# A node-and-expert kernel whose last layer norm is applied behind the products that read it

**Trace summary.** One profiled execution on the slowest core, in us unless ns is written; L12 is line 12 of the kernel. 1 busy time (PEld: TensorE's weight loads), 2 busy tenths in 40 slices (PEclk: granted clock), 3 DMA queues, 4 the chain that ended last, 5 costly groups with the idle time before them and its releaser, 6 DMA issues.

```text
span 249.5 us, 4313 instructions
## 1 busy us (share of the span) xinstructions
PE 227.9 (91%) x1864; PEld 129.4 (52%) x1864; DVE 75.8 (30%) x191; ACT 35.7 (14%) x86; POOL 24.4 (10%) x51
## 2 busy tenths in 40 slices
PE   0888999999999999795999998999899999999995
PEld 0544545445445444443777653444345665667873
DVE  4815152232232221424301035000324334113542
ACT  2011100200200210212231000000013343000012
POOL 2624111201201210002000000000000000000200
PEclk9999999999999999999799999999999999999999
DMA  7989999999999999999999999999999999100000
GB/s 247 419 326 426 421 421 421 424 424 421 422 418 423 424 421 424 424 421 423 426 421 419 415 421 423 424 417 421 399 416 421 424 420 414 65 4 0 3 0 32
DMA packets 13395, 88.14 MB, mean 353 GB/s; under 512 B 2112, under 2 KB 2752, under 8 KB 4800
## 3 DMA queue, kind: packets, MB, share of 16 engines
q1 hardware_dynamic: 12512, 87.20, 84.5%
q10 hardware_dynamic: 864, 0.66, 0.8%
HBM read 87.66 MB, written 0.20 MB: 352 GB/s over the span
## 4 chain that ended last, share of the span: by engine, by line
PE 76%; DMA 9%; DVE 5%; SPq 5%; issue 2%; ACT 1%; POOL 1%; DVEq 0%; ACTq 0%; POOLq 0%
PE ACC L402 60%; PE T L402 8%; DMA ring<-in_Wm 6%; SPq L294 4%; PE SM L402 4%; DMA ring<-in_ef 2%; PE T L429 2%; POOL pout L348 1%; DVE cols L965 1%; PE T L793 1%; DVE stat L940 1%; ACT cols L1308 0%; PE T L596 0%; PE T L799 0%; PE T L677 0%
## 5 line engine op out<-in xcount | busy, mean ns | idle before, releaser
L402 PE MATMUL ACC<-ring,cols 128*64 128x384 f32 (+3 forms) x576 | 62.6, 392 | 2.0 <-ACT cols L1308 0.8
L402 PEld LDWEIGHTS ACC<-ring,cols 128*64 128x64 f32 (+1 forms) x576 | 30.9, 128 | 27.8 <-issue 16.9
L402 PE MATMUL ACC<-ring,big 128*32 128x192 f32 (+1 forms) x336 | 32.2, 395 | 1.5 <-DVE big L1147 1.0
L402 PE MATMUL ACC<-ring,comb 128*64 128x384 f32 (+1 forms) x208 | 31.9, 456 | 0.0
L348 POOL TENSOR_TENSOR pout<-pin,nhalf 128x1 f32<-128x1 f32 x10 | 7.0, 705 | 191.9 <-DVE pin L949 159.5
L402 PE MATMUL ACC<-bias,ident 128*64 128x384 f32 (+4 forms) x142 | 25.5, 425 | 0.0
L402 PEld LDWEIGHTS ACC<-ring,big 128*32 128x32 f32 (+1 forms) x336 | 16.4, 121 | 16.3 <-issue 13.6
L402 PEld LDWEIGHTS ACC<-ring,comb 128*64 128x64 f32 x208 | 14.3, 137 | 14.5 <-issue 11.8
L402 PEld LDWEIGHTS ACC<-bias,ident 128*64 128x64 f32 (+2 forms) x142 | 9.5, 134 | 7.5 <-issue 5.8
L402 PE MATMUL ACC<-big,to_dst 128*64 128x384 f32 x64 | 12.3, 499 | 0.1
L1264 ACT ACTIVATE cols<-T 128x128 f32<-128x128 f32 x10 | 2.8, 278 | 64.0 <-PE T L429 57.9
(11 more groups left out here) (242 smaller groups left out, 223.8 us busy)
## 6 DMA issues: line engine op xcount, KB each, us to landing
ring<-in_fc SPq DMA_DIRECT2D x16, 1152.0 KB, 24.8
ring<-in_Wt SPq DMA_DIRECT2D x11, 1152.0 KB, 22.0
ring<-in_W1a SPq DMA_DIRECT2D x6, 1152.0 KB, 30.3
ring<-in_W1b SPq DMA_DIRECT2D x6, 1152.0 KB, 28.9
ring<-in_W SPq DMA_DIRECT2D x6, 1152.0 KB, 29.6
ring<-in_Wm SPq DMA_DIRECT2D x4, 1152.0 KB, 19.5
ring<-in_Wg SPq DMA_DIRECT2D x4, 1152.0 KB, 19.8
ring<-in_w SPq DMA_DIRECT2D x4, 768.0 KB, 26.9
```

What stands on the lines that cost most here:

```text
L402: return nc.tensor.matmul(o, lhsT, rhs, start=start, stop=stop)
```

**Old kernel.**

| what | value |
|---|---|
| median of 3 runs | 251.81 us (251.6 to 252.04) |
| profiled execution, its own time | 251.25 us |
| its span in the trace | 249.5 us |
| mean granted clock | 0.993 |
| PE busy | 227.9 us (91%) |
| DVE busy | 75.8 us (30%) |
| ACT busy | 35.7 us (14%) |
| POOL busy | 24.4 us (10%) |
| HBM traffic | 87.66 MB read, 352 GB/s over the span |

**Reference program.**

```python
x = x + _L1_gnn_ref(_layernorm(x), ...)     # ends in a layer norm "go" with ln_g, ln_b
xt = _layernorm(x)                          # "f1": the last normalisation, no gain or bias
x_enc = xt @ enc_w + enc_b                  # (64, 64)
route_prob = softmax(x_enc @ sw_w + sw_b)   # (64, 8)
routes, onehot = argmax(route_prob), one_hot(argmax(route_prob))
h = gelu(einsum('td,edr->ter', xt, w1) + b1)          # 8 experts of 64
out = einsum('ter,erd->td', h * onehot, w2) + onehot @ b2
return x + out * max(route_prob)
```

**Modification.** The transposition, the encoder's product and the first expert product take `x3` itself. With mean m and root r, `((x3 - m) r) @ W` is `(x3 @ W) r - m r colsum(W)`. GpSimd adds up the six row blocks of `w1` and `encw`, TensorE adds over the partitions with a column of -0.5, and DVE applies r and the mean (times 2, for the half) behind the products.

```diff
@@ -208,12 +208,17 @@
         msg = big[:, 0:MSGS * D].rearrange("p (k c) -> p k c", k=MSGS)
 
         combine_w = edges2[:, :, :, :].rearrange("p j q n -> p (j q n)")[:, 0:2 * SB * P].rearrange("p (q k n) -> p q k n", q=2, k=SB)
+        w1_sum = big[:, 3072:3072 + X * R]
         dispatch_w = sb("dispatch_w", [P, P])
         soft = sb("soft", [P, N])
         soft2 = sb("soft2", [P, 1 + SB, P])
+        enc_sum = soft
         mx = sb("mx", [P, HJ])
         ssum = sb("ssum", [P, HJ])
         rsum = sb("rsum", [P, HJ])
+        enc_mean = ssum[0:R, 0:1]
+        lg_bias, lg_mean = sb("lg_bias", [P, X]), sb("lg_mean", [P, X])
+        hid_bias, hid_in = row[:, 0:4 * R], keep[:, 0:4 * R]
         enc_t = sb("enc_t", [R, 2, N])
         lg = sb("lg", [P, X])
         route_e = sb("route_e", [P, X])
@@ -254,6 +259,8 @@
         typed_ready, typesel_ready = sem("typed_ready"), sem("typesel_ready")
         pair_turned, pq_left, pq_round, pq_rest = (sem(n) for n in ("pair_turned", "pq_left", "pq_round", "pq_rest"))
         tail_bias = sem("tail_bias")
+        tail_sums, enc_mean_made, enc_mean_kept, tail_rows_made, hid_ready = (sem(n) for n in (
+            "tail_sums", "enc_mean_made", "enc_mean_kept", "tail_rows_made", "hid_ready"))
         left_made, left_ready, left_turned, left_cols = (sem(n) for n in ("left_made", "left_ready", "left_turned", "left_cols"))
         right_ready, right_turned, right_cols = (sem(n) for n in ("right_ready", "right_turned", "right_cols"))
         pair_ready, gathered_left, gathered_right, msg_act, msg_dve, scattered = sem("pair_ready"), sem("gathered_left"), sem("gathered_right"), sem("msg_act"), sem("msg_dve"), sem("scattered")
@@ -392,8 +399,23 @@
             pool.wait_ge(gate_red, TE // 2)
             link(nc.gpsimd.memset(combine_w, 0.0))
             done(nc.gpsimd.memset(probs, 0.0))
-            for name in POWERS[POWERS.index("f0"):]:
+            for name in ("f0", "tok", "g1"):
                 power(name)
+            k = LOAD["w1", 1]
+            pool.wait_ge(arrived[k % RING], 16 * sum(LOADS[m] not in BY_CHUNK for m in range(k % RING, k + 1, RING)))
+            pool.wait_ge(arrived[(k - 1) % RING], 16 * sum(LOADS[m] not in BY_CHUNK for m in range((k - 1) % RING, k, RING)))
+            pool.wait_ge(scattered, TE)
+            w1 = [slot("w1", i // 3)[:, i % 3 * X * R:(i % 3 + 1) * X * R] for i in range(NI)]
+            link(nc.gpsimd.tensor_tensor(w1_sum, w1[0], w1[1], ALU.add))
+            for i in range(2, NI):
+                link(nc.gpsimd.tensor_tensor(w1_sum, w1_sum, w1[i], ALU.add))
+            pool.wait_ge(encw_in, 16)
+            link(nc.gpsimd.tensor_tensor(enc_sum[:, :], encw[:, 0, :], encw[:, 1, :], ALU.add))
+            for i in range(2, NI - 1):
+                link(nc.gpsimd.tensor_tensor(enc_sum[:, :], enc_sum[:, :], encw[:, i, :], ALU.add))
+            nc.gpsimd.tensor_tensor(enc_sum[:, :], enc_sum[:, :], encw[:, NI - 1, :], ALU.add).then_inc(tail_sums, 1)
+            power("go")
+            power("f1")
 
 
         @block.tensor
@@ -838,12 +860,16 @@
                     if side == 0:
                         last.then_inc(left_made, 1)
 
+            def half_sum(n):
+
+                return nhalf[:, 0:1].to_broadcast([P, n])
+
+            pe.wait_ge(tail_sums, 1)
             for side in range(2):
-                if side == 1:
-                    pe.wait_ge(left_used, 1)
                 for h in range(2):
-                    c0 = h * 4 * R + side * 2 * R
-                    mm(ACC[2 * side][h * N:(h + 1) * N, 0:2 * R], pick(ROW_FFN1), bias[:, c0:c0 + 2 * R], True, False)
+                    c0, o = h * 4 * R + side * 2 * R, side * 2 * R
+                    mm(ACC[1][h * N:(h + 1) * N, o:o + 2 * R], half_sum(N), w1_sum[:, c0:c0 + 2 * R])
+                    mm(ACC[1][h * N:(h + 1) * N, 4 * R + o:4 * R + o + 2 * R], pick(ROW_FFN1), bias[:, c0:c0 + 2 * R])
 
             def keep_warm(n):
 
@@ -851,12 +877,15 @@
                     mm(T[0][:, 0:P], ident[:, :], ident[:, :])
 
             combine("go", 2)
-            keep_warm(11)
-
-
+            mm(T[2][0:R, 0:1], enc_sum[:, :], nhalf[:, :]).then_inc(enc_mean_made, 1)
+            keep_warm(2)
+            pe.wait_ge(sww_in, 16)
+            pe.wait_ge(enc_mean_kept, 1)
+            mm(T[2][:, X:2 * X], colp[0:R, C_ENCB:C_ENCB + 1].to_broadcast([R, P]), sww[:, :])
+            mm(T[2][:, 0:X], enc_mean.to_broadcast([R, P]), sww[:, :]).then_inc(tail_rows_made, 1)
+            keep_warm(5)
+            turn("x3", x3)
             combine("f1")
-            keep_warm(7)
-            turn("x3", row)
             pe.wait_ge(encw_in, 16)
             pe.wait_ge(cols_a, at(TURNS, "x3"))
             pe.wait_ge(cols_b, at(TURNS, "x3"))
@@ -875,18 +904,12 @@
                         ready("w1", i // 3)
                     if side == 0 and i == 3:
                         pe.wait_ge(enc_ready, 1)
-                        pe.wait_ge(sww_in, 16)
                         mm(T[2][:, 0:X], enc_t[:, :, :], sww[:, :]).then_inc(route_made, 1)
-                    if side == 1 and i == 4:
-
-                        pe.wait_ge(route_ready, 1)
-                        nc.tensor.transpose(ACC[3][:, 0:N], route_pad[:, :], ident[0:N, 0:N]).then_inc(route_turned, 1)
-                        exp_turn(0)
                     w = slot("w1", i // 3).rearrange("p (i c) -> p i c", i=3)
                     for h in range(2):
                         c0 = h * 4 * R + side * 2 * R
                         last = mm(ACC[2 * side][h * N:(h + 1) * N, 0:2 * R], cols[:, i, :], w[:, i % 3, c0:c0 + 2 * R],
-                                  False, i == NI - 1)
+                                  i == 0, i == NI - 1)
                     if side == 1 and i % 3 == 2:
                         last.then_inc(ring_used, 1)
                 if side == 0:
@@ -908,6 +931,9 @@
                 return last
 
 
+            pe.wait_ge(route_ready, 1)
+            nc.tensor.transpose(ACC[3][:, 0:N], route_pad[:, :], ident[0:N, 0:N]).then_inc(route_turned, 1)
+            exp_turn(0)
             pe.wait_ge(exp_cols, 1)
             ready("w2", 0)
             exp_product(0, 0)
@@ -1207,21 +1233,44 @@
             dve.wait_ge(ring_used, used("Wout"))
             link(v.tensor_tensor(tmp[:, LEFT:HALF], acc[1][:, 0:HALF - LEFT], keep[:, LEFT:HALF], ALU.add))
             moments("go", tmp[:, LEFT:HALF], 1)
+            dve.wait_ge(enc_mean_made, 1)
+            v.tensor_copy(enc_mean, T[2][0:R, 0:1]).then_inc(enc_mean_kept, 1)
             ko = COMBINES.index("go")
             link(v.scalar_tensor_tensor(out=hrow[:, :], in0=tmp[:, :], scalar=mv[:, ko, 0:1], in1=rows4[:, 1, :],
                                         op0=ALU.subtract, op1=ALU.mult))
-            link(v.scalar_tensor_tensor(out=x3[:, :], in0=hrow[:, :], scalar=root("go"), in1=x2[:, :],
+            v.scalar_tensor_tensor(out=x3[:, :], in0=hrow[:, :], scalar=root("go"), in1=x2[:, :],
+                                   op0=ALU.mult, op1=ALU.add).then_inc(rows_ready, 1)
+            dve.wait_ge(rows_ready, at(ROWS, "x3"))
+
+            kf = COMBINES.index("f1")
+            v.bn_stats(stat6[:, 0:6], x3[:, :]).then_inc(stats_ready, 1)
+            collect("x3")
+            dve.wait_ge(tail_rows_made, 1)
+            v.tensor_copy(lg_mean[:, :], T[2][:, 0:X])
+            link(v.tensor_tensor(lg_bias[:, :], T[2][:, X:2 * X], tail[:, 0:X], ALU.add))
+            dve.wait_ge(combined, kf + 1)
+            link(v.bn_aggr(mv[:, kf, :], SM[:, 0:12]))
+            qf = POWERS.index("f1")
+            v.tensor_scalar(pin[:, qf:qf + 1], mv[:, kf, 1:2], EPS, None, ALU.add).then_inc(power_asked, 1)
+            dve.wait_ge(enc_made, 1)
+            v.tensor_copy(enc_t[:, :, :], ACC[3][0:R, 0:N].unsqueeze(1).to_broadcast([R, 2, N])).then_inc(enc_ready, 1)
+            r = root("f1")
+
+            link(v.tensor_scalar(small[:, 0:1], mv[:, kf, 0:1], r, 2.0, ALU.mult, ALU.mult))
+            link(v.scalar_tensor_tensor(out=lg_bias[:, :], in0=lg_mean[:, :], scalar=small[:, 0:1], in1=lg_bias[:, :],
                                         op0=ALU.mult, op1=ALU.add))
-
-
-            moments("f1", x3[:, :])
-            normalise(row[:, :], "f1", x3[:, :]).then_inc(rows_ready, 1)
-            collect("x3")
-            dve.wait_ge(enc_made, 1)
-            v.tensor_scalar(enc_t[:, :, :], ACC[3][0:R, 0:N].unsqueeze(1).to_broadcast([R, 2, N]),
-                            colp[0:R, C_ENCB:C_ENCB + 1], None, ALU.add).then_inc(enc_ready, 1)
+            v.tensor_scalar(hid_bias, ACC[1][:, 0:4 * R], small[:, 0:1], None, ALU.mult).then_inc(hid_ready, 1)
+            dve.wait_ge(hid_ready, 1)
+            v.tensor_tensor(hid_bias, hid_bias, ACC[1][:, 4 * R:8 * R], ALU.add).then_inc(hid_ready, 1)
+            dve.wait_ge(hid_ready, 2)
+            dve.wait_ge(w1_made, 1)
+            v.scalar_tensor_tensor(out=hid_in[:, 0:2 * R], in0=ACC[0][:, 0:2 * R], scalar=r, in1=hid_bias[:, 0:2 * R],
```

(13 more changed lines are left out.)

**Predicted.** The prediction took a serial chain of small operations from the third layer's normalisation on as the bound. The encoder's 2.7 us gain shrinks to 0.4 us at the routing maximum, with perhaps 0.1 us for bias products: 251.45 us, range 250.8 to 252.1.

**Outcome.** Change in run time: +0.36%.

The changed kernel took 253.1 us as the median of 20 executions (251.45 to 256.01), the kernel before 251.75 us (251.44 to 253.03). The ratio of changed to before is 1.0036, with a 95% interval of 1.002 to 1.0053; it leaves out the two longest executions (255.34 and 256.01 us), counted as disturbed. The forecast was 251.45 us; the kernel became slower.

The account below looks back on a forecast made before the run.

Parts of the forecast that it names:

- The sum behind the forecast: From x3's statistics to the routing maximum: encoder 2.7 us earlier, most lost again, 0.4 us left; clock loss not included.
- idle for almost 2 us: TensorE's wait ahead of the routing transposition, which the prediction named as the place where the clock could be lost.
- rival: After the wait ahead of the routing transposition, TensorE gets half the clock: last 3 us double, about 254.5 us; slower 0.13.
- the encoder starts far earlier: After x3's statistics: the copy waits only for them, so the encoder starts at about 235.6 us, 2.7 us earlier.
- nearly all of that is lost again: Between encoder and routing maximum: the maximum starts at 240.1 us in place of 240.48, so 0.4 us is left.
- DVE scales the second half of the products ahead of the maximum: Before the routing maximum: DVE waits for all 36 passes, ending near 239.7 us, then one more scaling of 0.3 us.
- the bias work hidden: On DVE ahead of the routing maximum: power, mean and bias work ends near 239.2 us and costs nothing.
- GpSimd's five adds of 512 columns: Weight sums on GpSimd: about 6.7 us, done long before 231 us.
- the doubled bias products: Ahead of the combination of x3's statistics: they may cost 0.1 us.

**Why the prediction was wrong.**

**The main cause.** The change leaves TensorE without work between the experts' first products and the routing: it waits 1.79 us for DVE, and in both traced executions it is granted half the clock (0.50 in place of 1.00) about 2 us after it has resumed. In the first of them the products from there to the end, the same as before, take 1.67 us more. Thirteen of 20 executions took 252.9 us or more, all at a lowered mean clock; six of the other seven took 251.45 to 251.80 us. With seven unread products in the gap, and everything else of the change in place, the kernel took 251.48 us instead of about 253.1 us, with a clock of 1.00 throughout the last stretch of its trace, and was 0.2% faster than the kernel before (ratio 0.9977, interval 0.9959 to 0.9994).

**The step that failed.** The sum behind the forecast put the cost of the clock at nothing, and gave no reason for it. The prediction saw this gap ("idle for almost 2 us") and wrote the half clock down, but only as a rival: slower got a chance of 0.13, and the forecast of 251.45 us and the range of 250.8 to 252.1 were built for a clock that holds. What the runs showed in its place is 1.67 us added in the profiled execution, and 13 of 20 executions at 252.9 us or more. The rival's price was over-estimated: "its last 3 us of work would double", to 254.5 us, while 1.67 us were added, because the clock fell only at about 244.5 us, over 2 us after TensorE had resumed, and came back before the end. The median of 253.1 us lies between the rival's 254.5 us and the forecast.

**What was right.** The prediction said that the encoder starts far earlier and that nearly all of that is lost again. So it was: from the start of x3's statistics, the encoder's weights came 2.63 us earlier (1.21 us in place of 3.84), the routing maximum only 0.36 us (forecast 0.4). The cause was named too: DVE scales the second half of the products ahead of the maximum and so waits for all of them. When that scaling was moved behind the routing, the kernel took 250.37 us (ratio 0.9943), 1.1 us less than with the gap filled, and the maximum came 1.07 us earlier. That is about half of the 2.27 us that were lost; the rest, by that kernel's trace, is DVE's bias work and first scaling, which run ahead of the logits. The prediction called the bias work hidden, which holds only while the maximum waits for all products. With the gap filled, the kernel took 251.48 us, close to the forecast of 251.45 us: 0.5 us less than the kernel before beside it (251.96 us), with 0.36 us forecast.

**Smaller terms.** GpSimd's five adds of 512 columns took 6.6 us (6.7 forecast) and its last sum ended at 220.70 us, over 10 us before TensorE needs it; they cost nothing. Relative to the last products of the graph network, x3's statistics start 0.21 us later, where 0.1 us had been forecast for the doubled bias products.

**What stays open.** A gap of 1.75 us put into the kernel before (by 1.74 us of extra additions on DVE) cost little beyond that delay in two of four executions, while one took 256.85 us; a gap of 3.53 us cost 2.6 us more than its own delay in the median, at a lowered mean clock in all five. Why the changed kernel, with 1.79 us, loses the clock so often isn't settled. It also has next to no work in the 1.0 us behind its gap (two transpositions, then 0.38 us of waiting), where the kernel before has eight passes behind its transpositions; that this decides was not tried. Nor does the 1.67 us explain the longest executions of the changed kernel: the six with mean clocks of 0.973 to 0.982 had spans of up to 253.5 us, and none of them was traced.

**What to carry to other kernels.**

Taking operations off a chain is worth only what the next join leaves, so keep short decisions (a routing) ahead of wide scalings that depend on more products. When work that used to fill a wait of TensorE moves ahead of it, the wait becomes an idle stretch, and its price is read from the granted clock in windows of 1 us behind it, over enough executions to see two groups. If the gap can't be closed, fill it with unread products.

**What was not expected of the hardware.**

The clock fell with a delay: in the first trace of the changed kernel it was still 1.00 during the idle stretch and for the first 2 us behind it, and 0.50 from about 244.5 to 247.9 us, while TensorE was fully busy. So the slow rows are not where the cause is: filling the wait more than 2 us ahead of them took the loss away. The same program came out with and without this loss, in 20 executions from 251.45 to 256.01 us. The Trainium skill (TensorE: Matmul & The Clock Gate, "Part 1: The HAM clock gate") says of the slow products at a kernel's start that their number varies between runs of one kernel. The slow stretch here, at the kernel's end, varied too: in two traced executions of the changed kernel the first eight passes behind the gap took 1.08 and 1.38 us.
